# Attention with exact maxima on one core: the maxima turned behind T 6, both halves of a unit weighed together, exponents in a ring of ten

### Which function is being tuned?

```python
def attention(q, k, v):                      # q: layernorm(x); k = v = ctx_512; 32 query heads, 8 KV heads, depth 16
    scores = einsum('bkgsd,bktd->bkgst', qh, kh) / sqrt(16)
    return einsum('bkgst,bktd->bkgsd', softmax(scores), vh)

def ffn(x):                                  # ternary weights: gate and up 1408 x 512, down 512 x 1408
    g, u = (x @ gate_w.T) * gate_s, (x @ up_w.T) * up_s
    return (silu(g) * u) @ down_w.T * down_s

x = x + tanh(g_xattn) * attention(layernorm(x), ctx_512, ctx_512)   # x: 8 x 256 x 512, ctx_512: 8 x 256 x 128
x = x + tanh(g_ffn) * ffn(layernorm(x))
```

### What does the change do?

- `turn_maxima(u + 2)` goes from behind T 3 to behind T 6, which is behind `turn_output(u - 1)` now: it waits for the division of the output of unit u - 1 (`o_normed`), and `turn_output` for the maxima turned in the unit before. ScalarE copies the maxima behind exponent 6, and SyncE places them at the end of its step.
- `weigh` for both halves of unit u - 1 is called behind T 1 of unit u. Before, half 1 of unit u - 1 stood there and half 0 of unit u behind T 5.
- The exponents go to a ring of 10 tiles of 512 columns, in place of one tile with 8.
- The ORs are spread otherwise: 11 of the 16 stand in fewer units from batch 2 to batch 7, unit 0, and five are done together in batch 7, unit 1. The AND and the reduction of the flag go from unit 1 to unit 2 of the last batch, the transpose of the flag from the end of unit 1 to T 7 of unit 2, and its reading behind the first half of the rows of the first chunk.
- `ident_zero` is left out; its place is taken by `o_sb`.

```diff
--- before.py
+++ after.py
@@ -60,6 +60,7 @@
 XSLOTS = 5
 EPS = 1e-5
 LOW_BITS = 0xFFF
+PSLOTS = 10
 WARMUP, BUSY = 24, 4
 RSCALE = 1.0 / float(D) ** 0.5
 
...
@@ -86,9 +87,8 @@
     return W_ORDER[at:at + (2 if k == 2 and b < 4 else 1)] if b < B - 1 else []
 
 
-GATHERED = {(1, 2): (0,), (2, 1): (1,), (2, 2): (2,), (3, 1): (3,), (3, 2): (4,), (4, 1): (5,), (4, 2): (6,),
-            (5, 1): (7,), (5, 2): (8,), (6, 0): (9,), (6, 1): (10,), (6, 2): (11,), (6, 3): (12,), (7, 0): (13,),
-            (7, 1): (14, 15)}
+GATHERED = {(2, 1): (0,), (3, 1): (1,), (3, 2): (2,), (4, 1): (3,), (4, 2): (4,), (5, 1): (5,), (5, 2): (6,),
+            (6, 0): (7,), (6, 1): (8,), (6, 2): (9,), (7, 0): (10,), (7, 1): (11, 12, 13, 14, 15)}
 
 
 def build(nc, x, ctx_n, ctx_t, g_xattn, g_ffn, weights, gate_s, up_s, down_s, out):
...
@@ -144,7 +143,7 @@
         keys = [[sb(att, f"keys{n}{h}", [DROWS, UKV, T], F32R) for h in range(2)] for n in range(2)]
         v_raw = sb(att, "v_raw", [P, TT, KV * D])
         v_aug = [sb(att, f"v_aug{h}", [P, TT, UKV, VW]) for h in range(2)]
-        probs = sb(att, "probs", [P, TT, PAIRS, UG * S])
+        probs = [sb(att, f"probs{n}", [P, UG * S]) for n in range(PSLOTS)]
         o_sb = sb(att, "o_sb", [P, UG * S])
         rden = sb(att, "rden", [P, UG * ST, PAIRS])
         negmax = [sb(att, f"negmax{h}", [P, UH * ST]) for h in range(2)]
...
@@ -341,8 +340,6 @@
                     place_maxima(1)
                 if u + 4 < ALL:
                     pass_q(u + 4)
-                if u + 2 < ALL:
-                    place_maxima(u + 2)
                 if k == 0 and b >= 2:
                     store_x1(b - 2)
                 if k == 2 and last:
...
@@ -364,6 +361,8 @@
                         load_weights(n)
                     else:
                         copy_weights(n)
+                if u + 2 < ALL:
+                    place_maxima(u + 2)
             def next_x(b, k):
                 if k == 1:
                     if b >= 2:
...
@@ -707,15 +706,12 @@
                     batch_moments(b + 3, 0, True)
                 if k == 0 and 1 <= b < B - 2:
                     batch_moments(b + 2, 1, False)
-                if last and k == 1:
+                if last and k == 2:
 
                     dve.wait_ge(w_seen, WPIECES)
                     dve.tensor_scalar(bits[:, :], bits[:, :], LOW_BITS, None, ALU.bitwise_and).then_inc(flag_step, 1)
                     dve.wait_ge(flag_step, 1)
                     dve.tensor_reduce(low_col[:, :], bits[:, :], AX.X, ALU.max).then_inc(flag_step, 1)
-                if last and k == 2:
-                    dve.wait_ge(flag_turned, 1)
-                    dve.tensor_reduce(low_flag[:, :], tr_ps[0:1, 0:P], AX.X, ALU.max).then_inc(flag_done, 1)
                 if maxed:
                     maxima(u + AHEAD, 0)
                     maxima(u + AHEAD, 1)
...
@@ -799,6 +795,8 @@
                         dve.tensor_scalar(down_gate[:, :], down_row[:, :], tgates[:, 1:2], None, ALU.mult).then_inc(scales_done, 1)
                     if b == LAST and k == 2:
                         rows_low(0, 0, 1)
+                        dve.wait_ge(flag_turned, 1)
+                        dve.tensor_reduce(low_flag[:, :], tr_ps[0:1, 0:P], AX.X, ALU.max).then_inc(flag_done, 1)
                         rows_low(0, 1, 0)
             invert(UNITS * B - 1)
             for g in range(UG):
...
@@ -826,11 +824,12 @@
                 act.activation(m_rows[u % 2][:, :], tr_ps[0:2 * UH * ST, 0:P], ACT.Copy).then_inc(m_copied, 1)
 
             def exponents(u, j, reused):
-                tt, i = divmod(j, PAIRS)
-                act.wait_ge(t_done, 2 * PAIRS * u + j + 1)
-                if i == 0 and reused:
-                    act.wait_ge(pv_done, TT * (u - 1) + tt + 1)
-                act.activation(probs[:, tt, i, :], t_ps[j % 2][:, :], ACT.Exp, scale=RSCALE).then_inc(exp_done, 1)
+
+                n = 2 * PAIRS * u + j
+                act.wait_ge(t_done, n + 1)
+                if j in (2, PAIRS + 2) and reused:
+                    act.wait_ge(pv_done, TT * (u - 1) + j // PAIRS + 1)
+                act.activation(probs[n % PSLOTS][:, :], t_ps[j % 2][:, :], ACT.Exp, scale=RSCALE).then_inc(exp_done, 1)
 
             def copy_output(u):
                 act.wait_ge(pv_done, TT * (u + 1))
...
@@ -861,8 +860,6 @@
                 if started:
                     copy_output(u - 1)
                 exponents(u, 2, started)
-                if u + 2 < ALL:
-                    copy_maxima(u + 2)
                 exponents(u, 3, started)
                 if last and k == 2:
                     for v in range(ALL - UNITS, ALL):
...
@@ -871,6 +868,8 @@
                 exponents(u, 4, started)
                 exponents(u, 5, started)
                 exponents(u, 6, started)
+                if u + 2 < ALL:
+                    copy_maxima(u + 2)
                 exponents(u, 7, started)
                 if last and k == 2:
                     rows_high(0, 1, 0)
...
@@ -969,7 +968,8 @@
                     if reused:
                         pe.wait_ge(o_copied, u)
                 for i in range(PAIRS):
-                    mm = pe.matmul(o_ps[i * VW:(i + 1) * VW, :], v_aug[h][:, tt, kv_of(k, i), :], probs[:, tt, i, :],
+                    mm = pe.matmul(o_ps[i * VW:(i + 1) * VW, :], v_aug[h][:, tt, kv_of(k, i), :],
+                                   probs[(2 * PAIRS * u + PAIRS * tt + i) % PSLOTS][:, :],
                                    start=(tt == 0), stop=(tt == TT - 1))
                 mm.then_inc(pv_done, 1)
 
...
@@ -1036,21 +1036,12 @@
                 shifted(b, k, 0, started)
                 shifted(b, k, 1, started)
                 if started:
-                    weigh(*before, 1, True)
+                    for tt in range(TT):
+                        weigh(*before, tt, u > 1)
                 shifted(b, k, 2, True)
                 if scored:
                     scores(u + AHEAD, 0)
                 shifted(b, k, 3, True)
-                if u + 2 < ALL:
-                    if u < 2:
-                        pe.wait_ge(m_copied, u + 2)
-                    elif k == 3 and norming:
-                        pe.wait_ge(qt_copied, 2 * (b + 2) + 1)
-                    elif k == 0 and not last:
-                        pe.wait_ge(qt_copied, 2 * (b + 1) + 2)
-                    else:
-                        pe.wait_ge(o_normed, u - 1)
-                    turn_maxima(u + 2)
                 if last and k == 2:
 
                     pe.wait_ge(max_done, PAIRS * UNITS * B)
...
@@ -1059,22 +1050,30 @@
                     scores(u + AHEAD, 1)
                 shifted(b, k, 4, True)
                 if started:
-                    if u + 2 < ALL:
-                        pe.wait_ge(m_copied, u + 3)
-                    elif last and k == 2:
-                        pe.wait_ge(flag_done, 1)
-                    else:
-                        pe.wait_ge(o_normed, u - 1)
+                    pe.wait_ge(m_copied, min(u + 2, ALL))
+                    if k == 3 and norming:
+                        pe.wait_ge(qt_copied, 2 * (b + 2) + 1)
+                    elif k == 0 and not last:
+                        pe.wait_ge(qt_copied, 2 * (b + 1) + 2)
                     turn_output(u - 1)
                 shifted(b, k, 5, True)
-                weigh(b, k, 0, started)
                 if between:
                     between(0)
                 shifted(b, k, 6, True)
+                if u + 2 < ALL:
+                    if started:
+                        pe.wait_ge(o_normed, u)
+                    else:
+                        pe.wait_ge(m_copied, u + 2)
+                    turn_maxima(u + 2)
                 if between:
                     between(1)
                 if scored:
                     scores(u + AHEAD, 2)
+                if last and k == 2:
+                    pe.wait_ge(o_normed, u)
+                    pe.wait_ge(flag_step, 2)
+                    pe.transpose(tr_ps[0:1, 0:P], low_col[:, :], ident[:, :]).then_inc(flag_turned, 1)
                 shifted(b, k, 7, True)
                 if last and k == 2:
                     turn_rows(0, 1, 0)
...
@@ -1083,12 +1082,8 @@
                 if scored:
                     scores(u + AHEAD, 3)
                 if norming and k >= 2:
-                    pe.wait_ge(o_normed, u)
+                    pe.wait_ge(m_copied, u + 3)
                     turn_queries(b + 2, k - 2)
-                if last and k == 1:
-                    pe.wait_ge(o_normed, u)
-                    pe.wait_ge(flag_step, 2)
-                    pe.transpose(tr_ps[0:1, 0:P], low_col[:, :], ident[:, :]).then_inc(flag_turned, 1)
                 if between:
                     between(3)
 
...
@@ -1161,7 +1156,8 @@
 
 
                 step(LAST, UNITS - 1, False, True, lambda q: gate_up(0, 0, (q,)))
-                weigh(LAST, UNITS - 1, 1, True)
+                for tt in range(TT):
```

(6 more changed lines are left out.)

### Where does the old version spend its time?

How to read it: one execution, slowest core, us unless ns; L and a number is a source line. 1 busy time by engine, 2 the same in 40 slices (tenths; PEclk the granted TensorE clock), 3 DMA queues, 4 the chain that set the end, 5 groups by cost and what they waited for, 6 DMA issues and landing times.

```text
span 545.0 us, 8012 instructions
## 1 busy us (share of the span) xinstructions
PE 508.7 (93%) x2769; PEld 366.8 (67%) x2769; DVE 316.8 (58%) x434; ACT 241.3 (44%) x434; POOL 266.2 (49%) x317
## 2 busy tenths in 40 slices
PE   1989999999899999999599999999999999999994
PEld 1986665656565655555257888888888888888883
DVE  5758888888888888888723332434235252442324
ACT  1006777767677777766473222222222221321220
POOL 7754556776867676642703215342344316252122
PEclk9989999999999999999899999999999999999998
DMA  4534877769878574866101300122001500012002
GB/s 116 164 100 120 237 203 217 230 187 241 221 220 245 155 232 140 226 178 151 40 2 56 139 0 0 40 81 111 0 0 38 192 0 0 0 66 89 0 1 79
DMA packets 38962, 61.55 MB, mean 113 GB/s; under 512 B 4496, under 2 KB 23952, under 8 KB 38416
## 3 DMA queue, kind: packets, MB, share of 16 engines
q1 hardware_dynamic: 38928, 61.11, 38.7%
HBM read 35.40 MB, written 17.04 MB: 96 GB/s over the span
## 4 chain that ended last, share of the span: by engine, by line
PE 76%; DVE 9%; POOL 7%; issue 3%; DMA 1%; ACT 1%; SPq 0%; POOLq 0%; DVEq 0%
PE gu_ps L1127 30%; PE acc_ps L1138 15%; PE t_ps L958 9%; PE o_ps L972 8%; PE s_ps L940 7%; DVE negmax L645 6%; POOL m_parts L505 2%; PE tr_ps L979 2%; PE gu_ps L988 1%; PE t_ps L1002 1%; POOL keys L491 1%; PE tr_ps L926 1%; PE tr_ps L946 1%; POOL qt_parts L471 1%; DMA k_raw<-ctx_t 1%
## 5 line engine op out<-in xcount | busy, mean ns | idle before, releaser
L645 DVE TENSOR_REDUCE negmax<-s_ps 128x4 f32<-128x1024 f32 x128 | 152.4, 1220 | 37.7 <-PE s_ps L940 36.9
L833 ACT ACTIVATE probs<-t_ps 128x512 f32<-128x512 f32 x256 | 148.7, 596 | 49.9 <-PE t_ps L958 42.1
L1127 PE MATMUL gu_ps<-xt_hi,w_sb 128*128 128x512 f32 x352 | 139.7, 397 | 0.4 <-DVE hid L761 0.4
L1127 PE MATMUL gu_ps<-xt_lo,w_sb 128*128 128x512 f32 x352 | 138.8, 394 | 0.0
L586 POOL TENSOR_TENSOR hid_lo<-hid,hid_hi 128x512 fp32r<-128x512 f32 x44 | 56.8, 1291 | 144.7 <-ACT hid_hi L894 144.7
L958 PE MATMUL t_ps<-q_st,keys 67*128 67x512 f32 x256 | 111.4, 450 | 1.2 <-ACT probs L833 0.9
L756 DVE SCALAR_TENSOR_TENSOR silu<-th,gu_ps 128x512 f32<-128x512 f32 x44 | 30.2, 687 | 137.0 <-ACT th L886 137.0
L958 PEld LDWEIGHTS t_ps<-q_st,keys 67*128 67x128 f32 x256 | 47.4, 191 | 60.5 <-ACT probs L833 58.7
L940 PE MATMUL s_ps<-keys,q_st 65*128 65x256 f32 x512 | 85.8, 290 | 1.1 <-ACT qt L820 0.7
L940 PEld LDWEIGHTS s_ps<-keys,q_st 65*128 65x128 f32 x512 | 76.2, 191 | 7.8 <-ACT qt L820 0.9
L886 ACT ACTIVATE th<-gu_ps,half_gs 128x512 f32<-128x512 f32 x44 | 30.3, 689 | 109.0 <-PE gu_ps L1127 109.0
(11 more groups left out here) (59 smaller groups left out, 448.2 us busy)
## 6 DMA issues: line engine op xcount, KB each, us to landing
q_st<-qt_parts SPq DMA_DIRECT2D x128, 128.0 KB, 3.6
w_scratch<-weights SPq DMA_DIRECT2D x16, 528.0 KB, 4.6
w_sb<-w_scratch SPq DMA_DIRECT2D x16, 528.0 KB, 4.5
x_ring<-x SPq DMA_DIRECT2D x8, 512.0 KB, 5.1
k_raw<-ctx_t SPq DMA_DIRECT2D x32, 128.0 KB, 2.9
x_scratch<-x_ring SPq DMA_DIRECT2D x8, 512.0 KB, 3.3
c_ln<-x_scratch SPq DMA_DIRECT2D x4, 1024.0 KB, 6.9
c_res<-x_scratch SPq DMA_DIRECT2D x4, 1024.0 KB, 5.3
```

Source lines behind the costliest of these rows:

```text
L645: dve.tensor_reduce(negmax[u % 2][:, 4 * t:4 * t + 4], s_ps[t % 2][:, :, :], AX.X, ALU.max, negate=True).then_inc(max_done, 1)
L833: act.activation(probs[:, tt, i, :], t_ps[j % 2][:, :], ACT.Exp, scale=RSCALE).then_inc(exp_done, 1)
L1127: mm = pe.matmul(gu_ps[slot][:, half, :], as_kind(w[:, k, i * P:(i + 1) * P]), as_kind(part[:, k, :]), start=(k == 0 and part is xt_hi), s ...
```

### How fast was the old version?

| | before |
|---|---|
| median of 3 runs | 548.92 us (547.56 to 549.59) |
| the profiled execution: its time, its span | 546.95 us, 545.0 us |
| TensorE (PE) busy, whole span | 508.7 us, 93% |
| VectorE (DVE), ScalarE (ACT), GpSimd (POOL) busy | 58%, 44%, 49% |
| 60 to 160 us: PE, DVE, ACT, POOL busy; granted clock | 97.06, 85.16, 74.00, 68.80 us; 1.00 |
| 160 to 260 us: the same | 95.22, 86.14, 72.39, 59.94 us; 1.00 |
| 260 to 290 us: PE, DVE busy; granted clock | 24.03, 13.56 us; 0.89 |
| T matmuls from 60 to 260 us | 217, which is 27.1 units, 7.4 us each |
| one OR of a piece of weights (VectorE) | 1.27 us (mean of 14) |

### Faster or slower?

New time over old: 1.1013, so slower.

| | before | after |
|---|---|---|
| median | 548.24 us (545.69 to 549.59) | 603.83 us (602.44 to 605.91) |
| ratio after to before | | 1.1013, 95% interval 1.096 to 1.1066 |
| span of the profiled execution, mean granted clock | 545.0 us, 0.987 | 600.9 us, 0.928 |

A forecast was written before the change was run, and what follows sets the result against it. The prediction took TensorE to bound the kernel where the change acts. It summed 548.9 + 35 (stall) - 9.4 (split maxima) - 7 (mode changes) - 3 (flag) = 564.5, say 565 us, range 552 to 575.

The forecast's parts named there:

- The bound and the stall: TensorE binds; behind T 6 the turned maxima wait for the division, about 1.2 us idle per unit, 35 us in 29 units.
- the exponents don't bind: In the attention units, the exponents and their ring were said not to bind; no time was set for them.
- the gains: Subtracted: 9.4 us of waits for the split maxima, about 7 us of mode changes, perhaps 3 us at the flag.
- The term for the changes of mode: One change into and one out of the weighing mode less per unit, about 0.2 us each unit, 7 us in 31 units.
- the waits for the split maxima: TensorE's waits for the split maxima, 9.4 us in 15 places, were to be removed.
- The ORs and the flag: Of 4.8 us at the flag perhaps 3 saved, because five ORs now precede the divisions of batch 7, unit 1.
- The strongest case for the other side: VectorE starts its maxima earlier and takes up the stall: 532 to 538 us; faster by over 0.5% had chance 0.14.

### Why the forecast had the direction but missed the size

**The outcome and its cause.** The kernel went from 548.2 to 603.8 us. Each of the two moves is harmless or good without the other, and together they are bad:

| with the new ORs, flag and ring of exponents | weighing in two places | weighing in one go |
|---|---|---|
| maxima turned behind T 3 | 549.4 us | 539.0 us |
| maxima turned behind T 6 | 549.5 us | 603.8 us (the change) |

With the weighing gone from between T 5 and T 6, TensorE reaches the turned maxima about 1 us before VectorE has divided the output out of the shared bank. It stands idle there in 28 units, and after most of these stretches its granted clock falls to half for a while (0.86 on average from 60 to 260 us, 1.00 before). Matmuls put into the idle time, whose result nobody reads, brought the clock back to 1.00 and the time to 574.2 us. That splits the loss: 29.7 us are the lower clock (603.83 - 574.17), 35.1 us the wait itself (574.17 - 539.04), and 8.3 us are gained by the rest of the change, weighing in one go included (547.3 us before in those runs, 539.0 with the maxima turned behind T 3 again). As the medians come from different sets of runs, each part is good to some 4 us.

**The bound and the stall: right.** The forecast took the start of T 6 and the end of the division from one unit of the trace before, moved T 6 to where the weighing had begun, and got a wait of 1.2 us in 29 units, 35 us. In the trace after, T 6 starts at 174.11 us and the turned maxima at 175.62, 1.51 us behind it, where 0.34 us pass behind T 6 when nothing waits (158.22 to 158.56 before): 1.17 us lost in a unit, and the wait alone cost 35.1 us by the times. The idle time in the table of waits, 34.0 us in 29 waits, is close to 35 us in part by luck: 28 waits make up 28.4 us of it, and the one of 5.6 us comes from the five ORs, of which the forecast spoke in another term. That the exponents don't bind, as the forecast said, was not so: T 6 starts only when exponent 4 has ended, 0.49 us behind T 5, which here only takes the place of idle time at the division.

**The step that failed: the clock was left out of the sum.** The forecast had no term for it and so priced every matmul behind the stall at its duration at full clock; the kernel lost 29.7 us there. With the idle time filled, and so without that loss, it took 574.2 us, inside the forecast's 552 to 575 us, though not at its 565 us. The other 10 us come from the gains: it subtracted 19.4 us, and they came to 8.3 us. The windows show the clock at 0.50 from 177 to 180 us, where TensorE had been idle for 1.00 us until 175.6 us, and then the four query transposes take 1.01 us and the weighing up to 3.6 us in place of 1.9 us. The table of before held the hint: after the one wait of 4.8 us at the flag its clock was 0.89 from 260 to 290 us. The Trainium skill, page "TensorE: Matmul & The Clock Gate", section "HAM oscillation — how this bites in real kernels", describes a loop in which each wait sends the next tile of matmuls off at the low clock, and warns of idle gaps well longer than the ones here. The pattern is the one seen here, but in this trace waits of 1.0 us, one per unit, were followed by the half clock in most units; the measurement goes further than the rule of that section.

**The term for the changes of mode: nearly nothing in place of 7 us.** The forecast subtracted 7 us for one change into and out of the weighing less per unit, and 9.4 us for the waits for the split maxima. Weighing in one go by itself was worth about 10 us (549.4 to 539.0 us with the maxima behind T 3, 5 to 15 us by the intervals). In it the waits for the split maxima fell from 9.5 to 1.7 us. The likely reason is that the double weighing ahead of T 2 makes TensorE reach the turning of the maxima 0.85 us later, when GpSimd has split them; most of the waits before were 0.52 us. What is left, 2.6 us, is no more than the noise. The trace with the maxima behind T 3 and the weighing in one go shows why it is small: T 5 with T 6 became 0.90 us shorter by losing the 8 matmuls between them, the weighing of 16 became 0.85 us longer than one of 8, and the net is 0.05 us a unit. T 6 now starts 0.49 us behind T 5, because exponent 4 has to end first. So the step that said the exponents don't bind cost the forecast this term. The Trainium skill, page "TensorEngine Tiling (Array Packing)", section "Key Properties", says that a change of tiling mode drains TensorE; no run here measured such a drain by itself.

**The ORs and the flag: nothing.** Of the 4.8 us wait at the flag the forecast counted 3 us as saved. With both moves undone and ORs, flag and ring left as changed, the kernel took 549.4 us, 1.0017 of before (0.9982 to 1.0051). The wait at the flag is gone there, but TensorE waits 6.8 us for `c_norm` of GpSimd in the same part of the last batch. The ORs thinned out in the middle did not take the waits for the maxima away either (9.5 us against 9.4 us). And in the kernel after the five ORs put together in the last batch take 8.44 us ahead of the division, so TensorE waits 5.6 us there, which these lines show (VectorE; start, duration; the second is the first of the five ORs by itself, from a narrower window):

```profile
312.81 8.44 DVE L670 TENSOR_TENSOR bits<-bits,w_sb 128x1056 int32<-128x1056 int32 x5
312.81 2.98 DVE L670 TENSOR_TENSOR bits<-bits,w_sb 128x1056 int32<-128x1056 int32 x1
321.17 0.25 DVE L652 RECIPROCAL rden<-tr_ps 128x16 f32<-128x16 f32 x1
```

**The strongest case for the other side**, that VectorE would start its maxima earlier and take up the stall, did not come: the maxima of block 0 can't start before score block 0, and that stands behind the longer weighing. VectorE waited for score blocks for 86.1 us in 58 places after (40 to 350 us), against 30.7 us in 56 places before (40 to 290 us).

**What stays open.** That the later turning is what removed the waits for the split maxima is argued from the trace; no run moved it alone. The 29.7 us were measured with matmuls of another shape in the gap; how much idle time per unit the clock would stand was not tried, nor whether gaps of 1.0 us lower it with the weighing in two places. Why TensorE waits for `c_norm` in the last batch was not tested. With the division moved between maxima 0 and 1 (558.6 us) the kernel is still 19.5 us slower than with the maxima behind T 3; its trace shows gaps, of 0.3 us before score block 3 among them, but no run separated them.

### What carries over to other kernels?

When a forecast finds a wait of about 1 us per period on the engine that bounds the kernel, and that engine is TensorE, the wait can have two prices: its own length, and the half clock after it. Here 35 us of waits brought 30 us of lower clock. Filling the gap with matmuls that nobody reads tells the two apart in one run. Before a gain is counted for a matmul that moves up, look at what else it waits for: T 6 lost the weighing in front of it and met the end of exponent 4. And before a block of work is moved, look at what it hides where it stands: the weighing between T 5 and T 6 covered the division.

### What did the runs show of the hardware?

- With idle stretches of 1.0 us, once per unit of 8 to 10 us, the mean granted clock from 60 to 260 us was 0.86; with the same stretches filled by matmuls it was 1.00. The fall in the unit shown began 1.4 us after TensorE had gone back to work, so the slow matmuls are not the ones next to the gap.
- The fall did not follow every gap of the kernel after (20 falls against 27 waits from 60 to 308 us): the unit whose wait ended at 167.6 us went through its weighing in 1.92 us, at full clock, while the one before and the one after met the half clock.
- An int32 OR of 128 x 1056 on VectorE took 1.25 us. Of five in a row, 8.44 us together, the first took 2.98 us and the other four 1.26 us each. That first one, from 312.81 us on, overlaps the addition of 128 x 1024 on GpSimd that ran from 312.32 to 314.67 us; in the kernel before the first of two ORs, beside the same addition, took 3.01 us. No run took the addition away.
